# Gate and up low-rank terms in one product of 256 columns

### Which function is being tuned?

```python
def _matmul_lora(x, w, a, b):
    out = einsum('bsd,hd->bsh', x, w)
    return out + einsum('bsr,hr->bsh', einsum('bsd,rd->bsr', x, a), b)

gate = _matmul_lora(x, gate_w, gate_a, gate_b)      # x: 1024 x 512, hidden 1376, rank 16
up = _matmul_lora(x, up_w, up_a, up_b)
out = _matmul_lora(silu(gate) * up, down_w, down_a, down_b)

x = x + 0.5 * ffn(layernorm(x))
x = x + attention(layernorm(x))                     # 32 heads, latent attention, causal
x = x + 0.5 * ffn(layernorm(x))                     # the same ffn weights
```

### What does the change do?

Gate's factors now stand in rows 0 to 15 of each group of 32, up's in rows 16 to 31. The group of 32 rows stands three times (96 rows, LROWS), of which one has the low parts of one factor and one those of the other; in the factor of tile j, gate's rows fill the first 128 columns and up's the next 128, with zeros between. One product with a 128-column block of the other factor as weights gives gate and up for this block, in 256 columns. A bank then holds gate and up for half of the k blocks, so that weight sums, high and low parts are made by halves of both (`part`) and not by gate and up. The down delta is as before, on rows 0 to 15 of each group. The loaded factors have 96 rows where there were 48.

```diff
-LROWS = 3 * RANK
-A_LOW, B_LOW = slice(2 * RANK, 3 * RANK), slice(0, RANK)
-LP_WIDTH, LT_WIDTH = 3 * D, 3 * P
+LROWS = 6 * RANK
+B_LOW, A_LOW = slice(0, 2 * RANK), slice(2 * RANK, 4 * RANK)
+LP_WIDTH, LT_WIDTH = 2 * D, 3 * P
...
+        def part(w, i, low):
+            if i == 2:
+                return w[:, 4 + low, :]
+            return w[:, low:4:2, i * 2 * P:(i + 1) * 2 * P]
...                                                  # delta, on TensorE
+                if d == 2:
                     pe.wait_ge(s_lplo, 1)
...
                 if i < 2:
-                    for k in range(KD):
-                        mm = pe.matmul(b[:, k * P:(k + 1) * P], LP[:, i * D + k * P:i * D + (k + 1) * P],
-                                       LT[:, j % 2, i * P:(i + 1) * P], start=(k == 0), stop=True, skip_group_check=True)
+                    for k in range(2):
+                        mm = pe.matmul(b[:, k * 2 * P:(k + 1) * 2 * P], LP[:, (2 * i + k) * P:(2 * i + k + 1) * P],
+                                       LT[:, j % 2, 0:2 * P], start=(k == 0), stop=True, skip_group_check=True)
...                                                  # gate_or_up
-                    if n == 0 and c == 0 and j == 0 and k == 0:
+                    if first and i == 0 and k in (0, 2):
+                        if (w, x) == (0, 0) and k == 2:
+                            pe.wait_ge(s_whi, 2)
                         if w == 1:
-                            pe.wait_ge(s_wlo0, i + 1)
-                        if x == 1:
-                            pe.wait_ge(s_xlo[0], CT)
+                            pe.wait_ge(s_wlo0, k // 2 + 1)
+                    if first and k == 0 and x == 1:
+                        pe.wait_ge(s_xlo[0], CT)
+                    if n == 0 and c == 0 and j >= 1 and i == 0 and (k, w, x) == (2, 0, 0):
+                        pe.wait_ge(s_wlo, 3 * (j - 1) + 2)
...                                                  # lora_lo
-                for r, c in ((B_LOW, slice(0, 2 * P)), (A_LOW, slice(2 * P, 3 * P))):
-                    nc.vector.tensor_tensor(LT[r, j % 2, c], WF[slot(j)][r, 4, c], LT[r, j % 2, c].bitcast(F32),
-                                            ALU.subtract).then_inc(s_ltlo, 1)
+                nc.vector.tensor_tensor(LT[B_LOW, j % 2, :], WF[slot(j)][B_LOW, 4, 0:LT_WIDTH],
+                                        LT[B_LOW, j % 2, :].bitcast(F32), ALU.subtract).then_inc(s_ltlo, 1)
...                                                  # weight_full
-                w = WF[slot(j)][:, 2 * i + 1, :]
-                nc.vector.tensor_tensor(w, delta_bank(d)[:], w, ALU.add).then_inc(s_full, 1)
+                w = part(WF[slot(j)], i, 1)
+                b = delta_bank(d)[:]
+                if i < 2:
+                    w = w.rearrange("p i (k n) -> p i k n", k=2)
+                    b = b.rearrange("p (k i n) -> p i k n", k=2, i=2)
+                nc.vector.tensor_tensor(w, b, w, ALU.add).then_inc(s_full, 1)
...                                                  # weight_hi, on ScalarE
-                nc.scalar.copy(W[slot(j)][:, 2 * i, :], WF[slot(j)][:, 2 * i + 1, :]).then_inc(s_whi, 1)
+                nc.scalar.copy(part(W[slot(j)], i, 0), part(WF[slot(j)], i, 1)).then_inc(s_whi, 1)
```

More of the change, by code:

```diff
@@ L493, in first_chunk @@
                 pool.wait_ge(s_lphi, 1)
-                c = slice(0, 2 * D)
+                c = slice(0, D)
                 nc.gpsimd.tensor_tensor(LP[A_LOW, c], LPraw[A_LOW, c], LP[A_LOW, c].bitcast(F32),
@@ L500, in first_chunk @@
                     pool.wait_ge(s_whi, i + 1)
-                    nc.gpsimd.tensor_tensor(W[slot(0)][:, 2 * i + 1, :], WF[slot(0)][:, 2 * i + 1, :],
-                                            W[slot(0)][:, 2 * i, :].bitcast(F32), ALU.subtract).then_inc(s_wlo0, 1)
+                    nc.gpsimd.tensor_tensor(part(W[slot(0)], i, 1), part(WF[slot(0)], i, 1),
+                                            part(W[slot(0)], i, 0).bitcast(F32), ALU.subtract).then_inc(s_wlo0, 1)
                 second_half(0, 2)
@@ L617, in delta @@
                     pe.wait_ge(s_lpa, 1)
+                if d == 2:
                     pe.wait_ge(s_lplo, 1)
                 if i == 0:
-                    pe.wait_ge(s_ltlo, 2 * (j + 1))
+                    pe.wait_ge(s_ltlo, j + 1)
                 if d == 4:
@@ L631, in delta @@
                 if i < 2:
-                    for k in range(KD):
-                        mm = pe.matmul(b[:, k * P:(k + 1) * P], LP[:, i * D + k * P:i * D + (k + 1) * P],
-                                       LT[:, j % 2, i * P:(i + 1) * P], start=(k == 0), stop=True, skip_group_check=True)
+                    for k in range(2):
+                        mm = pe.matmul(b[:, k * 2 * P:(k + 1) * 2 * P], LP[:, (2 * i + k) * P:(2 * i + k + 1) * P],
+                                       LT[:, j % 2, 0:2 * P], start=(k == 0), stop=True, skip_group_check=True)
                 else:
-                    mm = pe.matmul(b[:], LT[:, j % 2, 2 * P:3 * P], LP[:, 2 * D:3 * D], start=True, stop=True)
+                    mm = pe.matmul(b[:], LT[:, j % 2, 2 * P:3 * P], LP[:, D:2 * D], start=True, stop=True)
                 mm.then_inc(s_delta, 1)
@@ L643, in gate_or_up @@
                     pe.wait_ge(s_wl[j], 16)
-                if n == 0 and c == 0 and j == 0:
+                first = n == 0 and c == 0 and j == 0
+                if first:
                     pe.wait_ge(s_whi, i + 1)
@@ L1494, in weight_full @@
                 dve.wait_ge(s_delta, d + 1)
-                if d < 2:
-                    dve.wait_ge(s_raw0[i], 16)
-                elif d == 2 or i == 0:
+                if d == 0:
+                    dve.wait_ge(s_raw0[0], 16)
+                    dve.wait_ge(s_raw0[1], 16)
+                elif d == 2 or (i == 0 and j > 0):
                     dve.wait_ge(s_raw[j], 16)
-                w = WF[slot(j)][:, 2 * i + 1, :]
-                nc.vector.tensor_tensor(w, delta_bank(d)[:], w, ALU.add).then_inc(s_full, 1)
+                w = part(WF[slot(j)], i, 1)
[4 more added lines that the diff above has]
+                nc.vector.tensor_tensor(w, b, w, ALU.add).then_inc(s_full, 1)
             def weight_lo(d):
@@ L1505, in weight_lo @@
                 dve.wait_ge(s_whi, d + 1)
-                nc.vector.tensor_tensor(W[slot(j)][:, 2 * i + 1, :], WF[slot(j)][:, 2 * i + 1, :],
-                                        W[slot(j)][:, 2 * i, :].bitcast(F32), ALU.subtract).then_inc(s_wlo, 1)
+                nc.vector.tensor_tensor(part(W[slot(j)], i, 1), part(WF[slot(j)], i, 1),
+                                        part(W[slot(j)], i, 0).bitcast(F32), ALU.subtract).then_inc(s_wlo, 1)
             def hidden(n, c, j):
@@ L1541, in first_chunk @@
                 dve.wait_ge(s_lphi, 1)
-                c = slice(2 * D, 3 * D)
-                nc.vector.tensor_tensor(LP[B_LOW, c], LPraw[B_LOW, c], LP[B_LOW, c].bitcast(F32),
+                c = slice(D, 2 * D)
+                nc.vector.tensor_tensor(LP[A_LOW, c], LPraw[A_LOW, c], LP[A_LOW, c].bitcast(F32),
                                         ALU.subtract).then_inc(s_lplo, 1)
@@ L1900, in by_tile, with two @@
         return padded.reshape(HT, P, -1)
[L1902 to L1905, removed]
+    def two(gate, up, down):
+        n = gate.shape[-1]
+        c = n if n == P else 0
+        out = np.zeros(gate.shape[:-2] + (LROWS, c + n + down.shape[-1]), np.float32)
+        for r in range(0, LROWS, 2 * RANK):
+            out[..., r:r + RANK, 0:n] = gate
+            out[..., r + RANK:r + 2 * RANK, c:c + n] = up
+            out[..., r:r + RANK, c + n:] = down
         return out
@@ L1909, in ffn_weights @@
     w = np.concatenate([gate, up, by_tile(down_w.T)], -1)
-    lora_p = three(np.concatenate([gate_a, up_a, down_b.T], -1))
-    lora_j = three(np.concatenate([by_tile(b).transpose(0, 2, 1) for b in (gate_b, up_b, down_a.T)], -1))
+    lora_p = two(gate_a, up_a, down_b.T)
+    lora_j = two(*(by_tile(b).transpose(0, 2, 1) for b in (gate_b, up_b, down_a.T)))
     return [("ffn_w", w), ("lora_p", lora_p), ("lora_j", lora_j)]
```

### What did one profiled run look like?

How to read it: one execution, slowest core, us unless ns; L and a number is a source line. 1 busy time by engine, 2 the same in 40 slices (tenths; PEclk the granted TensorE clock), 3 DMA queues, 4 the chain that set the end, 5 groups by cost and what they waited for, 6 DMA issues and landing times.

```text
span 892.0 us, 13405 instructions
## 1 busy us (share of the span) xinstructions
PE 878.3 (98%) x4791; PEld 709.3 (80%) x4791; DVE 551.8 (62%) x1474; ACT 474.0 (53%) x1188; POOL 239.8 (27%) x286
## 2 busy tenths in 40 slices
PE   8999999999999999999999999999999999999998
PEld 7788888888876778787878777777877788888886
DVE  7877563444798777777777777777776721232222
ACT  5332223334699788888888878888876200010000
POOL 3002122231215534534354434433340130000000
PEclk9999999999999999999999999999999999999999
DMA  9974411100101111001110111010015910000001
GB/s 304 356 309 176 178 30 51 57 1 2 70 5 58 38 48 48 30 19 49 48 48 1 48 48 48 4 46 27 28 55 226 428 70 1 1 30 18 1 1 47
DMA packets 17362, 68.09 MB, mean 76 GB/s; under 512 B 2128, under 2 KB 3808, under 8 KB 14480
## 3 DMA queue, kind: packets, MB, share of 16 engines
q1 hardware_dynamic: 16880, 66.35, 20.2%
q10 hardware_dynamic: 416, 0.89, 0.3%
HBM read 47.84 MB, written 19.40 MB: 75 GB/s over the span
## 4 chain that ended last, share of the span: by engine, by line
PE 91%; DVE 4%; ACT 3%; issue 1%; DMA 1%; POOL 0%; SPq 0%; ACTq 0%; POOLq 0%
PE bank L666 27%; PE bank L679 13%; PE bank L899 13%; PE bank L971 9%; PE bank L944 7%; PE bank L923 7%; PE bank L854 2%; PE bank L834 2%; PE bank L855 2%; PE bank L857 2%; PE bank L856 2%; PE bank L858 2%; PE bank L823 1%; PE bank L733 1%; PE bank L633 1%; DVE PR L1699 1%
## 5 line engine op out<-in xcount | busy, mean ns | idle before, releaser
L666 PE MATMUL bank<-XT,W 128*128 128x512 f32 x1056 | 251.1, 391 | 0.7 <-ACT XT L1120 0.6
L666 PEld LDWEIGHTS bank<-XT,W 128*128 128x128 f32 x1056 | 196.6, 188 | 41.5 <-issue 0.8
L1276 ACT ACTIVATE PR<-PR,low 128x512 f32<-128x512 f32 (+3 forms) x256 | 142.6, 558 | 55.7 <-DVE low L1688 55.2
L554 POOL TENSOR_TENSOR QF<-QF,SB 64x512 f32<-64x512 f32 x64 | 82.1, 1282 | 237.6 <-DVE SB L1672 235.1
L1146 ACT ACTIVATE S<-bank 128x512 f32<-128x512 f32 x44 | 26.3, 598 | 194.0 <-PE bank L666 194.0
L1688 DVE CUSTOM_DVE_ANT_0 PR<-bank,mask 128x512 f32<-128x512 f32 (+3 forms) x256 | 116.2, 486 | 21.1 <-PE bank L899 18.4
L1513 DVE TENSOR_TENSOR H<-bank,S 128x512 f32<-128x512 f32 x44 | 30.4, 690 | 149.6 <-PE bank L666 149.6
L679 PE MATMUL bank<-W,HH 128*128 128x512 f32 x352 | 109.8, 393 | 1.1 <-issue 1.1
L923 PE MATMUL bank<-ident,PR 128*128 128x128 f32 x640 | 101.3, 275 | 4.3 <-DVE PR L1699 4.0
L1287 ACT COPY PT<-bank 128x512 f32<-128x512 f32 (+1 forms) x192 | 93.6, 512 | 21.4 <-PE bank L923 20.7
L971 PE MATMUL bank<-WVO,OT 128*128 128x512 f32 x384 | 102.2, 403 | 0.0
(11 more groups left out here) (146 smaller groups left out, 1233.2 us busy)
## 6 DMA issues: line engine op xcount, KB each, us to landing
w_scratch<-W SPq DMA_DIRECT2D x11, 1536.0 KB, 5.5
W<-w_scratch SPq DMA_DIRECT2D x11, 1536.0 KB, 10.0
PV<-in_pair_v SPq DMA_DIRECT2D x16, 576.0 KB, 3.8
WF<-in_ffn_w SPq DMA_DIRECT2D x10, 768.0 KB, 12.7
PQ<-in_pair_q SPq DMA_DIRECT2D x16, 448.0 KB, 4.5
xres<-in_x SPq DMA_DIRECT2D x4, 256.0 KB, 5.7
xres<-in_x SPq DMA_DIRECT2D x1, 1024.0 KB, 15.8
out<-xres SPq DMA_DIRECT2D x1, 1024.0 KB, 4.2
```

The lines of the kernel that those rows point to most:

```text
L554: nc.gpsimd.tensor_tensor(QF[r, h, :], QF[r, h, :], SB2[r, :], ALU.add).then_inc(s_qadd, 1)
L666: mm = pe.matmul(b[:], W[slot(j, n)][:, 2 * i + w, k * P:(k + 1) * P], XT[:, x, k, :], start=((k, w, x) == order[0]), stop=((k, w, x) == o ...
L1276: nc.scalar.activation(PR[u % 4][:, i:i + N], PR[u % 4][:, i:i + N], ACT.Exp, bias=low[:, u % 4, q:q + 1], scale=-1.0, accum_out=sums[:, u ...
```

### What were the times without the change?

| what | value |
|---|---|
| time, median of 3 runs | 893.75 us (893.71 to 893.84) |
| profiled execution, its own time | 893.69 us |
| its span in the profile | 892.0 us |
| TensorE busy | 878.3 us (98%) |
| VectorE, ScalarE, GpSimd busy | 551.8, 474.0, 239.8 us |
| chain that ended last, share of TensorE | 91% |
| TensorE busy from 20 to 30 us and 30 to 40 us | 9.47 and 9.39 us |
| TensorE busy from 40 to 100 us | 60.0 us |
| VectorE busy from 40 to 100 us | 44.6 us |
| granted TensorE clock | 0.998 of full speed |

### Faster or slower?

The edit hardly moved the run time (-0.36%).

| | kernel before | changed kernel |
|---|---|---|
| median, 7 runs each on one chip | 893.75 us (893.46 to 894.50) | 890.99 us (889.95 to 891.51) |
| ratio | | 0.9964 (95% interval 0.9954 to 0.9973) |
| profiled execution, time and span | 893.69 and 892.0 us | 891.28 and 889.5 us |
| granted TensorE clock, mean, profiled execution | 0.998 | 0.995 |

The account below looks back on a forecast made before the run. TensorE was taken to bound the kernel where the change acts; 16 deltas at 0.14 us save 2.2 us, the stretch before 30.6 us counts zero, so 893.75 - 2.2 = 891.5 us, range 889.8 to 893.4.

Parts of the forecast that it names:

- TensorE's time counts one for one behind 30 us: From 40 to 100 us TensorE is always busy; time taken out there should shorten the kernel about one for one.
- 16 deltas: Of 22 gate and up deltas, 16 (from tile 3 on) lie behind 30.6 us, each saving 0.14 us: 2.2 us.
- 0.14 us saved per delta: Each gate or up delta: four 128-column products, 0.40 us, become two of 256 columns, 0.26 us.
- The stretch ahead of 30 us at zero: Before 30.6 us little is left: early savings, waits and larger loads were together put at zero.
- 0.4 us wait of the first gate product: First gate product wants the second low part at 17.0 us, POOL gives it at 17.4; 0.28 us saved against this.
- TensorE's early savings lost in the wait for VectorE's ninth weight sum: At 29.5 us TensorE waits 1.14 us for DVE; what it saves just ahead is lost there.
- The estimated 0.3 us for VectorE's one operation on the factors: Ahead of the ninth weight sum, DVE's low-part work takes one operation for two, bringing the sum forward by 0.3 us.
- The larger loads delay x by 0.2 us: Loads at the start grow by 0.17 MB, which may delay the x tiles by 0.2 us.
- The rival, 895.2 us: Start: x 0.6 us late, gate products stall about 1 us per early tile, 3 us in all; slower by over 0.2%: 0.06.

### Why was the prediction right, and where its terms were off?

**The main cause.** The kernel got 2.8 us faster by the medians (893.75 to 890.99 us) because TensorE, which has no idle time from the first down product at 30 us to the end of the first chunk, spends 0.20 us less on each delta (low-rank product) of gate or up: two products of 256 columns, listed with 0.23 us, in place of four of 128 columns, listed with 0.40 us, and the rest in the products behind them. With the wide products put into the kernel before, and nothing else changed (its sums are then not the deltas, only its time can be used), it was 3.06 us faster at equal granted clock; with the wide products taken out of the changed kernel, and nothing else, it was 3.56 us slower, and its ratio to the kernel before was 0.9997 (0.9987 to 1.0006). Both directions were tried, so this is shown.

**TensorE's time counts one for one behind 30 us: right.** From the first down product to the second chunk the chain took 76.99 us before (30.61 to 107.60) and takes 73.99 us now (30.13 to 104.12). The 3.0 us are 15 deltas at 0.20 us: 0.17 us of the delta itself, the rest in the product stream behind it (2.75 for 2.79 us). I had counted 16 deltas, but the first of tile 3 starts at 29.07 us, ahead of TensorE's wait of 1.14 us for VectorE's ninth weight sum.

**0.14 us saved per delta: the term that was mis-sized.** It is 0.20 us. The forecast took 0.40 us for a delta of four 128-column products and 0.26 us for one of two 256-column products (0.13 us each). With these the sum was 2.2 us, where 3.0 us were measured. By the time from one tile to the next (9.31 us before, 8.91 us now, of which 36 products of 512 columns at 0.227 us and the down delta at 0.23 us are the same in both) a delta costs 0.46 us before and 0.26 us now. So the 0.26 us came true, and the 0.40 us was 0.06 us too small: the chain of waits lists this rest in the twelve products behind the delta (2.79 us, where 2.72 us is the length behind a 512-column product). By the chain's pieces alone it looks otherwise, 0.40 to 0.23 us, with 0.03 to 0.04 us more in the stream behind; the sum of both is the same 0.20 us. That 0.13 us was right is in part luck: it was read as the distance between a score product and a transpose of another kind, which starts at a modelled time.

The Trainium skill, "TensorE: Matmul & The Clock Gate", section "LDWEIGHTS (loading the stationary operand)", gives a weight load as the number of its columns divided by 1.2, in ns, thus an estimate of 107 ns for 128 columns. As a pace the trace agrees: a 128-column product with weights of its own takes 100 ns as the chain lists it and 115 ns by the tile's time. As the length of a load it does not: the records of these loads last 186 to 192 ns and overlap one another (four of them in 0.64 us). Section "Back-to-back issue gap" of the same page gives N / 2.4 + 2.5 ns for a lone product at full clock, 109 ns for 256 columns, an estimate from the page; the trace has 115 and 130 ns in the two ways of counting. The sustained figures of the same section for products with a load each, 81 ns at 128 and 131 ns at 512 columns, are not met here: 100 to 115 ns and 227 ns were measured, and the measurement decides. The reading that fits is that a 128-column product is held by its weight load and a 256-column one nearly hides it; no run here changed the weights' width, so it is not shown.

**The stretch ahead of 30 us at zero: nearly right, with both signs in it.** The forecast had a 0.4 us wait of the first gate product for GpSimd's second low part. It came: that product lasts from 15.30 to 18.84 us, 0.54 us longer than before. The forecast also had TensorE's early savings lost in the wait for VectorE's ninth weight sum. That was right and stronger than I said: with the wide products alone in the kernel before, TensorE came to this wait 1.12 us sooner and left it at 30.56 instead of 30.61 us. In the kernel before VectorE was busy without a gap when the first up product ended (it began its next product at 22.37 us with no idle time), so in the old layout not even the two deltas ahead of the first up product counted. The estimated 0.3 us for VectorE's one operation on the factors was 0.28 us per tile (from the start of this operation to the next weight sum 0.75 us before, 0.47 us after). In the changed kernel VectorE then waits 0.27 us for the up product, so the two deltas count again: with the first three tiles' deltas made of narrow products it was 0.42 us slower at equal clock, where a gain spread evenly over all 22 deltas would have made it over 1.0 us slower. The whole stretch from the first gate to the first down product gained 0.23 us.

**The larger loads delay x by 0.2 us: not seen.** The second x tile, which starts the chain, landed at 6.60 us and not at 6.96 us, and the first gate product started 0.25 us earlier. But this is scatter for the most part: over all traces the first gate product starts between 15.26 and 15.42 us with the new factors (five traces) and at 15.31, 15.50 and 15.55 us with the old ones (three traces). So the larger loads (384 KB for 288 KB of the factors that are loaded once, and 144 KB for 72 KB for each tile's) delayed nothing that can be seen, and of the 0.25 us no part is shown to be the change's.

**The rival, 895.2 us (x delayed by 0.6 us, and gate products that stall on the weights of the first few tiles): not seen.** The gate products did not stall on weights behind tile 0; from 31 to 104 us TensorE is busy for all of the 73 us, and its one longer wait ahead of that, 1.42 us, is the one for VectorE's ninth weight sum.

**The forecast time was 891.5 us and 890.99 us were measured, but two misses nearly cancelled, which was luck.** The work saved is worth 3.5 us at equal clock (893.66 and 890.18 us at 0.998; 3.45 us at 1.00 between the two kernels with transposes put into the idle place), not 2.2. Of this, 3.0 us lie behind 30 us and 0.23 us between the first gate and the first down product; the remaining 0.25 us are not traced to a cause. Of the seven runs of the changed kernel, four had a mean granted clock of 0.995 or 0.996, against 11 of 33 of the kernel before, and such a run is 1.0 us longer than one at 0.998. With its four later runs it is 5 of 11, so the share is not shown to differ; the gap by medians was 2.76 us in one job and 3.83 us in the other.

**What stays open:** whether anything in a kernel decides which length the half-clock stretch takes. The attempt to fill the idle place did not settle this, since it filled only its end.

### What carries over to other kernels?

Where a stream of products is narrow and each has weights of its own, make the moving side wider even if the added rows and columns are zeros: here twice the columns cost some 15% more time, so half as many products saved 0.20 us of 0.46 us. Price such a change by the time from one tile to the next in the trace, and not by the pieces of the narrow products alone, which left 0.06 us of each delta in the products behind them. Count the saving only in the stretch in which that engine never waits; ahead of a wait for another engine it turned into idle time (1.12 us sooner at the wait, 0.05 us sooner behind it). To judge a gain of some tenths of a per cent, compare runs at equal granted clock as well as medians.

### What did the runs show of the hardware?

- A product with 128 moving columns and a weight load of its own takes 0.10 us as the chain of waits lists it and 0.115 us by the time from one tile to the next, one with 256 columns 0.115 and 0.13 us, one with 512 columns 0.227 us, at a granted clock of 1.00.
- Around the end of 3.3 us in which TensorE stood idle for VectorE, the granted clock fell to 1.2 GHz. It came back to 2.4 GHz after 3.4 us in one trace of the changed kernel and after 6.8 us in another, with the same instructions. With the idle time cut to 2.1 us by transposes it fell in one trace and stayed at 2.4 GHz in another. Runs of the kernel before at 1.00, 0.998 and 0.995 or 0.996 took 892.96, 893.66 and 894.96 us, so the kernel's time moves by up to 2.0 us with this one place. The Trainium skill, "TensorE: Matmul & The Clock Gate", section "What's actually happening", has the gate at one of these two levels, by how busy TensorE has been, on a period that doesn't start with the kernel; two lengths for the same program agree with that.
- The second x tile's landing differs from one execution to another: 6.62, 6.89 and 6.96 us in three traces with the old factors, 6.59, 6.60 and 6.72 us in three with the new ones.
